# A four-layer kernel on one core: a reordered first layer, and down products of two tiles that share TensorE's row groups

**Profile.** One profiled execution on the slowest core, in us unless ns is written; L12 is line 12 of the kernel. 1 busy time (PEld: TensorE's weight loads), 2 busy tenths in 40 slices (PEclk: granted clock), 3 DMA queues, 4 the chain that ended last, 5 costly groups with the idle time before them and its releaser, 6 DMA issues.

```text
span 1038.2 us, 21409 instructions
## 1 busy us (share of the span) xinstructions
PE 934.6 (90%) x5858; PEld 776.1 (75%) x5859; DVE 629.5 (61%) x1819; ACT 427.7 (41%) x1144; POOL 470.3 (45%) x623
## 2 busy tenths in 40 slices
PE   5775699999989999999999999549689999999996
PEld 4222689999889999999999999449556666666664
DVE  5898725545535454555015455341588999999985
ACT  5954634444334444434344443363223333333322
POOL 1022034434333444344344443330258888888873
PEclk9997889999989999999999999869899999999999
DMA  5059746585879999675977755550000000000000
GB/s 183 3 183 360 237 159 185 171 240 162 202 224 278 279 300 292 187 220 161 276 220 227 223 164 152 150 110 2 1 1 16 15 15 15 15 15 15 15 15 26
DMA packets 126026, 148.33 MB, mean 143 GB/s; under 512 B 52560, under 2 KB 104604, under 8 KB 125344
## 3 DMA queue, kind: packets, MB, share of 16 engines
q1 hardware_dynamic: 111288, 128.67, 38.9%
q0 software_dynamic: 13680, 19.05, 9.8%
q10 hardware_dynamic: 1016, 0.14, 0.1%
HBM read 120.19 MB, written 31.84 MB: 146 GB/s over the span
## 4 chain that ended last, share of the span: by engine, by line
PE 79%; DVE 7%; ACT 5%; DMA 3%; SPq 2%; issue 2%; POOL 1%; ACTq 0%; DVEq 0%; POOLq 0%
PE bank L1081 24%; PE bank L1091 22%; PE bank L1246 15%; PE bank L1284 8%; PE bank L1258 2%; DMA W<-in_L_ffn_w 2%; PE bank L1190 1%; PE bank L1179 1%; PE bank L1110 1%; ACT R L666 1%; DVE stats L1436 1%; SPq L392 1%; PE bank L1169 1%; PE bank L1198 1%; DMA x_rows<-X,scatter_ids 1%
## 5 line engine op out<-in xcount | busy, mean ns | idle before, releaser
L1081 PEld LDWEIGHTS bank<-X,W 128*128 128x128 f32 x2272 | 268.2, 194 | 12.9 <-issue 8.5
L1081 PE MATMUL bank<-X,W 128*128 128x128 f32 x2272 | 269.2, 277 | 8.0 <-DMA W<-in_L_ffn_w 6.8
L1091 PE MATMUL bank<-W,X 128*128 x1136 | 257.0, 379 | 0.7 <-DVE X L1576 0.7
L518 POOL DMA_INDIRECT x_rows<-X,scatter_ids x71 | 115.2, 1622 | 259.2 <-ACT X L790 141.7
L1091 PEld LDWEIGHTS bank<-W,X 128*128 128x128 f32 x1136 | 210.3, 190 | 26.8 <-issue 1.1
L777 ACT ACTIVATE X<-bank,b1T 128x128 f32<-128x128 f32 x568 | 162.3, 369 | 100.2 <-PE bank L1081 99.6
L1576 DVE TENSOR_TENSOR X<-bank,X 128x256 f32<-128x256 f32 x71 | 30.2, 425 | 268.3 <-PE bank L1091 265.3
L1246 PE MATMUL bank<-W 128*128 128x352 f32 x512 | 160.5, 467 | 0.9 <-ACT W L838 0.9
L1565 DVE SCALAR_TENSOR_TENSOR W<-kac,W 128x64 f32<-128x64 f32 x511 | 146.1, 286 | 16.5
L1246 PEld LDWEIGHTS bank<-W 128*128 128x128 f32 x512 | 96.6, 194 | 50.7 <-issue 3.0
L790 ACT ACTIVATE X<-X 128x256 f32<-128x256 f32 x71 | 36.1, 509 | 205.3 <-DVE X L1576 205.3
(11 more groups left out here) (249 smaller groups left out, 1097.1 us busy)
## 6 DMA issues: line engine op xcount, KB each, us to landing
W<-in_L_ffn_w SPq DMA_DIRECT2D x79, 1024.0 KB, 5.6
x_rows<-X SPq DMA_DIRECT2D x16, 512.0 KB, 8.4
X<-in_L_attn_x SPq DMA_DIRECT2D x8, 512.0 KB, 8.7
t_rows<-k_rows SPq DMA_DIRECT2D x4, 1024.0 KB, 9.1
R<-t_rows SPq DMA_DIRECT2D x4, 1024.0 KB
X<-x_rows SPq DMA_DIRECT2D x8, 512.0 KB, 7.5
out<-X SPq DMA_DIRECT2D x32, 128.0 KB, 1.7
v_rows<-W SPq DMA_DIRECT2D x3, 1024.0 KB, 10.6
```

The source lines that it names most:

```text
L518: pool.indirect_dma_start(out=x2_rows, in_=y_out[k], in_offset=None, compute_op=ALU.add, out_offset=bass.IndirectOffsetOnAxis(ap=scatter_i ...
L1081: last = nc.tensor.matmul(bank(2 + 2 * k + hb)[:, P * q:P * q + P], w1_cur[k][:, kt, (4 * hb + q) * P:(4 * hb + q + 1) * P], xgT[k][:, kt, ...
L1091: last = nc.tensor.matmul(bank(6)[:, 0:D], hT[k][:, q, :], W2[:, bass.ds(e * (HT * D) + q * D, D)], start=(q == 0), stop=(q == HT - 1))
```

**Starting point.**

| | before |
|---|---|
| median of 3 runs | 1043.46 us (1043.21 to 1045.36) |
| the profiled execution's own time | 1040.0 us |
| its span in the trace | 1038.2 us |
| TensorE (PE) busy | 934.6 us, 90% |
| VectorE (DVE) busy | 629.5 us, 61% |
| GpSimd (POOL) busy | 470.3 us, 45% |
| ScalarE (ACT) busy | 427.7 us, 41% |
| chain of waits: L1246 (gate and up) | 15% of the span |
| chain of waits: L1284 (down products) | 8% |
| 840 to 880 us, busy of 40: PE, DVE, POOL, ACT | 40.00, 37.34, 33.58, 13.28 |
| 20 to 40 us, busy of 20: PE, DVE, ACT | 20.00, 16.20, 19.10 |

**Reference program.**

```python
# layer 1: x = layernorm(x + ssm(x))
xc = depthwise_conv(x, conv_w, taps=4) + conv_b
proj = xc @ Win + b_in                      # delta (16), B (32), C (32)
B_in, C = proj[..., 16:48] and proj[..., 48:80], means over pairs
A_bar = exp(softplus(delta) * A)
h = scan(A_bar, (A_bar - 1) / A * B_in)     # along the sequence
y = C * h @ Wout + b_out
# layer 2: mixture of 8 experts, top 2, D=256, H=1024; layer 3: long convolution
# layer 4: x = layernorm(x + fp4_linear(silu(fp4_linear(x, w_gate)) * fp4_linear(x, w_up), w_down))
def fp4_linear(x, w):                       # w_gate, w_up: 704 x 256, w_down: 256 x 704
    return fp4(x) @ fp4(w).T                # scale by block of 16, round to a grid of 4-bit values
```

**Modification.** In the last layer, the last 64 rows of the down products of two tiles are computed together behind the odd tile: the odd tile's rows are transposed into partitions 64 to 127, the weights' last 64 rows are kept twice, and two products of 64 rows each go to banks 4 and 5. The sums, variances, roots and output norms of both tiles of a pair are done in the odd tile's turn. In the first layer, loads, the gate's preparation, the routing products and the last convolutions are reordered, PSUM banks are assigned anew, and the output products take 64 rows each.

```diff
@@ ScalarE's loads
-            for k in range(2):
-                act.dma_start(kar[k * NK:(k + 1) * NK, :], ka).then_inc(s("consts_in"), 16)
             act.dma_start(edge, x[:, HL:HL + EDGE, :].rearrange("b r d -> b (r d)")).then_inc(s("consts_in"), 16)
-            act.dma_start(gwr[0:E, :], gate_w).then_inc(s("gw_in"), 16)
             for k in range(KT):
                 act.dma_start(winr[:, k, :], Win[k * P:(k + 1) * P, :]).then_inc(s("win_in"), 16)
+            act.dma_start(gwr[0:E, :], gate_w).then_inc(s("gw_in"), 16)
+            for k in range(2):
+                act.dma_start(kar[k * NK:(k + 1) * NK, :], ka).then_inc(s("gw_in"), 16)
@@ ScalarE, second half
-            rows_in(7)
+            rows_in(7, (0,))
             soft_log(1)
+            rows_in(7, (1, 2))
             a_bar(1)
@@ VectorE, first layer: convolve(0) now stands ahead of the gate's and w96's preparation
             convolve(5)
             soft_plus(0)
+            convolve(6)
             scan(0)
-            convolve(6)
             convolve(7)
@@ TensorE, first layer
-                pe.wait_ge(s("xT_ready"), 2 * u + 2)
+                pe.wait_ge(s("xT_ready"), 2 * B * (h + 1))
...
             def out_rows(j):
-                if j >= 3:
-                    pe.wait_ge(s("y1_read"), j - 2)
-                    pe.wait_ge(s("x1_psum"), j - 2)
-                for h in range(2):
-                    last = nc.tensor.matmul(psum[j % 3][:, h, :], scanC[:, P * j:P * (j + 1)], woB[:, 512 * h:512 * h + 512],
-                                            start=True, stop=(h == 1))
+                if j >= 2:
+                    pe.wait_ge(s("y1_read"), j - 1)
+                if j >= 4:
+                    pe.wait_ge(s("x1_psum"), j - 3)
+                for h, to in enumerate((sum_bank(j), out_bank(j))):
+                    own = slice(4 * NS * h, 4 * NS * (h + 1))
+                    nc.tensor.matmul(to, scanC[own, P * j:P * (j + 1)], woB[own, 512 * h:512 * h + 512], start=True, stop=(h == 1))
@@ GpSimd, last layer
-                if behind:
-                    root4(i - 2, k)
+                if behind and k == 1:
+                    root4(i - 3, 0)
+                    root4(i - 2, 1)
@@ ScalarE, last layer
-                nc.scalar.copy(wdnT[0:FLAST, FT - 1, k * P:(k + 1) * P], src[0:FLAST, FT - 1, :]).then_inc(s("wqT_ready"), 1)
+                nc.scalar.copy(wdnT[0:FLAST, FT - 1, k * P:(k + 1) * P], src[0:FLAST, FT - 1, :])
+                nc.scalar.copy(wdnT[P - FLAST:P, FT - 1, k * P:(k + 1) * P], src[P - FLAST:P, FT, :]).then_inc(s("wqT_ready"), 1)
...
-                if behind > 1:
-                    out_apply(i - 2, k)
+                if behind > 1 and k == 1:
+                    out_apply(i - 3, 0)
+                    out_apply(i - 2, 1)
@@ TensorE, last layer, hq_cols and down_q
-                    w = P if r < FT - 1 else FLAST
+                    w = P if r < FT - 1 or k else FLAST
+                    at_ = P * r if r < FT - 1 or k == 0 else FI - P
...
             def down_q(i, k):
-                for r in range(FT):
+                alone = isinstance(i, int) and i >= NT - 2
+                for r in range(FT if alone else FT - 1):
...
+                if k == 1 and not alone:
+                    for m in range(2):
+                        own = slice(FLAST * m, FLAST * (m + 1))
+                        last = nc.tensor.matmul(bank(4 + m)[:, 0:D], hqT[own, FT - 1, :], wdnT[own, FT - 1, :], start=False, stop=True)
                 last.then_inc(s("down_done"), 1)
@@ VectorE, last layer
             def add_down(i, k):
-                dve.wait_ge(s("down_done"), i + 2)
+                alone = isinstance(i, int) and i >= NT - 2
+                dve.wait_ge(s("down_done"), i + (2 if alone else 3 - k))
                 V.tensor_tensor(rows(i), rows(i), bank(4 + k)[:, 0:D], ALU.add).then_inc(s("down_read"), 1)
...
-                    if behind and j == 2:
-                        add_down(i - 2, k)
-                    if behind and j == 3:
-                        v = out_var(i - 2, k)
-                    if behind and 3 <= j < 6:
-                        nv = variance_step(j - 3, nv, *v)
+                    if behind and k == 1:
+                        if j == 2:
+                            add_down(i - 3, 0)
+                            add_down(i - 2, 1)
+                        if j == 3:
+                            v = out_var(i - 3, 0)
+                        if 3 <= j < 6:
+                            nv = variance_step(j - 3, nv, *v)
+                if behind and k == 1:
+                    variance(out_var(i - 2, 1))
...
-            for i in range(NT - 3, NT):
+            for i in range(NT - 4, NT):
                 add_down(i, i % 2)
```

More of the change, by code:

```diff
@@ L274, in step_rows, with unit_bank, sum_bank, out_bank @@
             return v.rearrange("p (b j) -> p j b", j=TB)[:, j, :]
+        UNIT_BANK = (2, 3, 4, 5, 2, 3, 4, 2)
+        BANK_BY = (None, None, None, None, 0, 1, 2, 4)
+        def unit_bank(u):
+            return bank(UNIT_BANK[u])
+        def sum_bank(j):
+            return bank((0, 1, 4, 2)[j % 4])
+        def out_bank(j):
+            return bank((3, 5)[j % 2])
         S = {}
@@ L326, in _ @@
             sp.wait_ge(s("proj_done"), 2 * B)
-            sp.wait_ge(s("logits_x"), 2 * B)
+            sp.wait_ge(s("logits_x"), 2)
             for e in range(E):
@@ L651, in first_taps @@
                 if u == 0:
-                    act.wait_ge(s("consts_in"), 16 * 5)
+                    act.wait_ge(s("consts_in"), 16 * 3)
                     act.wait_ge(s("padded"), 2 + B)
@@ L659, in first_taps, with rows_in @@
                                          bias=cb[:, k:k + 1], scale=cw[:, k, 0:1]).then_inc(s("first_tap"), 1)
-            def rows_in(u):
+            def rows_in(u, kinds=(0, 1, 2)):
                 h, b = u // B, u % B
                 act.wait_ge(s("proj_done"), u + 1)
-                for kind, row in enumerate((rowD, rowB, rowC)):
+                for kind in kinds:
+                    row = (rowD, rowB, rowC)[kind]
                     own = slice(2 * NS * kind, 2 * NS * (kind + 1))
-                    nc.scalar.activation(row[32 * b:32 * b + 2 * NS, HL * h:HL * (h + 1)], bank(2 + u % 4)[own, :],
+                    nc.scalar.activation(row[32 * b:32 * b + 2 * NS, HL * h:HL * (h + 1)], unit_bank(u)[own, :],
                                          ACT.Identity, bias=b_rows[own, kind:kind + 1]).then_inc(s("rows_in"), 1)
@@ L694, in _ @@
             rows_in(2)
+            rows_in(3)
             x_cols_in(7)
             first_taps(7)
-            rows_in(3)
             soft_log(0)
@@ L733, in _ @@
                     i = b * TB + j
-                    last = nc.scalar.activation(X[:, i, :], psum[j % 3][:, 0, D * b:D * (b + 1)] if b < 2 else X[:, i, :], ACT.Identity,
+                    last = nc.scalar.activation(X[:, i, :], sum_bank(j)[:, D * b:D * (b + 1)] if b < 2 else X[:, i, :], ACT.Identity,
                                                 bias=minus[:, i:i + 1], scale=rstd[:, i:i + 1])
@@ L845, in gate_silu, with h_evac @@
                                      ACT.Silu).then_inc(s("silu_ready"), 1)
-            def h_evac(i):
+            def h_evac(i, k):
                 act.wait_ge(s("hq_transposed"), 2 * i + 1)
@@ L852, in h_evac @@
                 nc.scalar.copy(hqT[:, 4, :], bank(7)[:, 0:P])
-                nc.scalar.copy(hqT[0:FLAST, FT - 1, :], bank(7)[0:FLAST, P:2 * P]).then_inc(s("hqT_ready"), 1)
+                own = slice(FLAST * k, FLAST * (k + 1))
+                nc.scalar.copy(hqT[own, FT - 1, :], bank(7)[own, P:2 * P]).then_inc(s("hqT_ready"), 1)
             def h_evac_last(i):
@@ L878, in tile @@
                 if behind > 0:
-                    h_evac(i - 1)
+                    h_evac(i - 1, 1 - k)
                 if ahead > 0:
@@ L924, in edges_turned @@
             def edges_turned():
-                pe.wait_ge(s("consts_in"), 16 * 5)
+                pe.wait_ge(s("consts_in"), 16 * 3)
                 for k in range(KT):
@@ L939, in gate_turned, with logits_in @@
                 last.then_inc(s("gwT_done"), 1)
-            def logits_in(u):
-                h, b = u // B, u % B
-                pe.wait_ge(s("xT_ready"), 2 * u + 2)
+            def logits_in(h):
+                pe.wait_ge(s("xT_ready"), 2 * B * (h + 1))
                 pe.wait_ge(s("gwT_ready"), 2)
                 for k in range(KT):
-                    last = nc.tensor.matmul(bank(6 + h)[32 * b:32 * b + 2 * NS, :], gwT[:, k, :],
-                                            xT[:, b, k, 1 + HL * h:1 + HL * (h + 1)],
-                                            start=(k == 0), stop=False, skip_group_check=True)
+                    for b in range(B):
+                        last = nc.tensor.matmul(bank(6 + h)[32 * b:32 * b + 2 * NS, :], gwT[:, k, :],
+                                                xT[:, b, k, 1 + HL * h:1 + HL * (h + 1)],
```

(113 more changed lines are left out.)

**Predicted.** TensorE, one tile per 8.54 us, at first sight set the last layer's pace. Sum: 1043.5 - 5.5 (first layer) + 0.3 (down weights) + 5 (loop) + 4 (end), about 1047 us; predicted 1046.5 us, range 1039 to 1051.

**Effect.**

| | before | after |
|---|---|---|
| median | 1044.41 us (1043.21 to 1055.1; the three runs above and a fourth) | 1073.92 us (1073.52 to 1079.12, 4 runs) |
| the profiled execution's own time | 1040.0 us | 1073.5 us |
| its span in the trace | 1038.2 us | 1071.3 us |
| TensorE, VectorE, GpSimd, ScalarE busy | 90%, 61%, 45%, 41% | 87%, 59%, 44%, 40% |
| the same, in us, from 800 to 1000 us | 200.0, 184.6, 163.9, 69.1 | 175.4, 166.3, 147.1, 63.9 |

What follows compares the result with a forecast made beforehand.

Steps and rivals of the forecast that it cites:

- the 1.3 us of one root: Last layer's loop: GpSimd forming two inverse roots in a row adds 1.0 to 1.3 us; 1.3 entered the sum.
- I expect no gain from the row groups, as the odd turn's chain grows: Last layer's loop: pairing rows saves TensorE 0.5 us per 17.09 us pair, but VectorE's chain grows by one sum; no gain.
- the prediction's second path: Last layer's loop: ScalarE waits for GpSimd's second root before evacuation and silu; silu ended 1.3 us ahead of its product.
- The pair may grow by 0.4 us, +5 us in all, at most +8: Last layer's loop: sum 0.3 plus root 1.3 minus slack 1.2; 13 pairs cost about +5 us (0 to +8).
- 0.3 us for the second sum: Last layer's loop: the added sum in the odd tile's turn, counted as 0.3 us a pair.
- 1.2 us of slack: Last layer's loop: margin of the silu ahead of the product needing it, subtracted as 1.2 us a pair.
- +4 us at the end: Kernel's end: tile 30's down products wait for tile 28's sum behind VectorE's last rounding, starting near 1027.5; about +4 us.
- The first layer gains 5.5 us: First layer: earlier convolutions and output products with half the rows each; most reaches the routing, -5.5 us (-3 to -7).
- 0.3 for turning the down weights: Turning the down weights was expected to add 0.3 us to the kernel's time.
- The forecast side, slower: Whole kernel: chances 0.55 slower, 0.25 faster, 0.2 within 0.2%.
- the 0.5 us that the prediction allowed: Strongest other way: second root hides, TensorE's saving counts, -0.5 us in each of 13 pairs, time near 1036 us.

**Why the prediction was wrong: the two roots in a row cost 2.9 us, not the 1.3 us of one root.**

The main cause of the measured outcome: the change does the sums, variances, roots and output norms of two tiles in one turn, and ScalarE, which works in order, waits for the second root before it evacuates the next tile and runs the silu. A pair of tiles went from 17.09 to 19.28 us, 24.9 us over the loop, of 33.1 us between the two profiled spans (29.5 us between the medians). With one variance, root and norm a turn again, and the row groups and paired sums kept, the pair took 17.00 us and the kernel 1054.4 us. With the norms alone moved behind the silu the pair took 18.06 us: 1.2 us of the loss were ScalarE's wait. The other 1.0 us stayed with both roots and both variances in one turn, and no run parts the two.

- "I expect no gain from the row groups, as the odd turn's chain grows": right as far as it goes: the row groups gave nothing in this loop, and the product did end up waiting for the silu (2.60 us, once a pair), as the prediction's second path had it.
- "The pair may grow by 0.4 us, +5 us in all, at most +8": this is the step that failed. The path was right, the size of its term was not. The prediction took 1.3 us for the second root, the length of the output root in the trace of before (885.43 to 886.76), and let the first stay as it was; the root right behind it already took 1.70 us there (886.73 to 888.43). After the change both roots took 4.27 us (907.04 to 911.31), 2.94 us more than the one: the first grew by 0.5 us, the second took the rest. With 0.3 us for the second sum and 1.2 us of slack, 0.3 + 2.94 - 1.2 = 2.0 us a pair, which is nearly the 2.19 measured. Both now run while VectorE works: the scaling of a 128x1 column took 0.26 us at 912.03, where VectorE stood still, and 1.14 us at 910.17, where it ended with VectorE's addition at 911.3. That VectorE's work is what lengthens them fits these rows, and no run isolated it.
- "+4 us at the end": the mechanism was right, down to the row. TensorE stood 5.76 us for the sum of tile 28. But the end grew by 6.7 us, since the granted clock was 0.50 (1.2 GHz) behind that stand, and the twelve products took 5.65 us instead of 3.05: these 2.6 us were not in the sum. With the sum of tile 28 moved between the two halves of the last rounding, 4.2 us of the end came back, and 2.7 us in the median.
- "The first layer gains 5.5 us": wrong, the experts began 0.5 us later. VectorE did start its first convolution at 9.27 instead of 13.35 us and ended the last one at 55.9 instead of 60.6. Most of the 4.6 us were lost in TensorE's queue: the projection of unit 7 stands there behind output products that wait for the scan, and began at 60.50 us as it had at 60.8; VectorE then waited 4.51 us for it. The first of these output products also ran at half clock, at a granted 0.52 from 52 to 56 us. The second softplus came 0.9 us sooner than before (66.45 against 67.39), the routing 0.1 us sooner (91.61 against 91.69), and the experts 0.5 us later; what took the last part was not tried. From the experts' start to the first gate product 0.4 us were lost, where the prediction had put 0.3 for turning the down weights. With the two projections ahead of the output products the experts began 2.05 us sooner than after the change, of which 0.95 us were left where the last layer begins.
- The range, 1039 to 1051 us, held a loop growth of 0 to 8 us and no more, and so missed 1073.9. In the traces the loop missed its term by 20 us, the first layer by 6 and the end by 2.7. The forecast side, slower, was right.

**What to carry to other kernels.**

When work of two turns is batched into one, price the batch by its place on every in-order engine it passes, not by its average: the engine that waits for the second half holds whatever stands behind it in its queue. Put such work behind the items that others wait for, and check that slack in microseconds; and the length of a small instruction at one place in a trace is no guide to its length at another, where other engines are at work. A saving on an engine is worth something only while that engine sets the pace. And for work moved ahead in one stream, follow the next engine's queue to see that its consumer moves too.

**What the runs showed of the hardware.**

- A tiny GpSimd instruction can be four times as long beside VectorE. The scaling (128x1) took 0.26 us alone and 1.09 to 1.14 us beside VectorE's steps with two inputs, and its end fell within 0.05 us of the end of theirs (908.91 against 908.86, 911.31 against 911.27). The Trainium skill (SBUF — State Buffer, "Who interferes with whom") says that a VectorE instruction with two SBUF inputs, or in a two-port mode, and a GpSimd instruction that reads SBUF exclude each other for a whole instruction; the trace agrees. That it is this exclusion that lengthens the scaling was not isolated by a run.
- Two products of 64 rows in different row groups overlap. In the first layer, the two output products (four instructions of 512 columns) follow one another at full clock in 1.71 us on full rows before and 1.06 us in two row groups after, 1.6 times as fast. The first fence is of before, the second of after; the start of the next products gives the lengths.

```profile
58.19 1.88 PE L1010 MATMUL bank<-V_first,R 128*128 128x512 f32 x4
59.90 1.02 PE L1012 MATMUL bank<-X,ident 128*128 128x512 f32 x2
```

```profile
58.48 1.13 PE L1024 MATMUL bank<-V_first,R 64*128 64x512 f32 x4
59.54 1.12 PE L1025 MATMUL bank<-X,ident 128*128 128x512 f32 x2
```

  In the last layer, the last 64 rows of two tiles in two row groups (four instructions of 256 columns) took 0.64 us to the next transposes, 896.27 to 896.91. Before, those of one tile alone (two instructions) took 0.62 us, 883.76 to 884.38. The first line is of before, the other two of after.

```profile
883.76 0.29 PEld L1284 LDWEIGHTS bank<-W 64*128 64x128 f32 x2 [0.33 <-issue]
```

```profile
896.27 0.70 PE L1306 MATMUL bank<-W 64*128 64x256 f32 x4
...
896.91 0.87 PE L1274 MATMUL bank<-ident,W 128*128 128x128 f32 x6
```

  So TensorE saved about 0.6 us a pair by these rows. Its busy time says about the same: 17.09 us a pair before, where it never stood, and 16.57 us (194.98 of 200 us, for a pair of 17.00) with the row groups and one root a turn. That is the 0.5 us that the prediction allowed; but it was spent in waiting. The Trainium skill (TensorEngine Tiling (Array Packing), "Theoretical Speedup") gives up to 2 times for two row groups; these runs show 1.6 times in the first layer, and in the last layer two tiles in the time of one, with the handover to the transposes in both times.
- Stands of TensorE of 5 to 9 us were followed by half clock in after: 8.6 us ahead of 51.9 us, 5.5 us ahead of 75.5 us, 5.8 us ahead of 1054.0 us. So long a stand is not needed: with the sum of tile 28 earlier, TensorE waited at most 1.13 us at a time from 1050 us on and was busy 1.05 of the 2.00 us from 1054 to 1056, and the granted clock was 0.55 from 1056.5 to 1058.5. The lines are of after, for the last two of its three stands (the window and its length in us; busy us of TensorE, its weight load, VectorE, ScalarE and GpSimd, with their instructions; then the granted clock, DMA share, GB/s):

```profile
1048.00:1053.00 5.00, 0.20 (x2) 0.00 (x0) 4.69 (x11) 0.90 (x3) 1.83 (x2) 0.96 0.00 0
1054.00:1059.00 5.00, 5.00 (x11) 3.63 (x12) 1.80 (x7) 0.00 (x0) 1.63 (x4) 0.50 0.00 0
75.00:79.00 4.00, 3.47 (x6) 1.34 (x7) 2.94 (x11) 1.80 (x4) 1.84 (x8) 0.50 1.10 348
80.00:84.00 4.00, 4.00 (x13) 1.19 (x12) 3.45 (x13) 2.48 (x5) 1.47 (x3) 1.00 1.10 348
```
